# A graph network's attention node stage: place one-hot from VectorE to GpSimd, and VectorE's order within a pass

### Which function is being tuned?

```python
h = jnp.maximum(_layernorm(x, axis=-1), 0.0)
x = x + _L0_gnn_ref(h, edge_index, ...)      # messages by edge type, GRU cell
h = jnp.maximum(_layernorm(x, axis=-1), 0.0)
x = x + _L1_gnn_ref(h, edge_index, ...)      # sum over edges, product with W, relu
h = jnp.maximum(_layernorm(x, axis=-1), 0.0)
x = x + _L2_gnn_ref(h, edge_index, ...)      # attention, softmax over each target's edges
h = jnp.maximum(_layernorm(x, axis=-1), 0.0)
x = x + _L3_gnn_ref(h, edge_index, ...)      # two SAGE convolutions

# the end of the attention layer, which the stage below adds to x
msg = xt[row] * alpha[..., None]
out = jax.ops.segment_sum(msg, col, num_segments=n)
```

### What does the change do?

With `norm`, GpSimd makes the one-hot of a pass, right behind its four window copies of that pass; VectorE's order is then result, shift, statistics instead of places, shift, result, statistics. Without `norm` the order is as it was.

```diff
+        def places(eng, q):
+
+            m, r = divmod(q, 4)
+            eng.wait_ge(l_s[m % 2], places_in(stage, m))
+            if q >= 2:
+                eng.wait_ge(spread_s, N0 + q - 1)
+            eng.tensor_scalar(pl[:, q % 2, :], lr[:, m % 2, r * W:(r + 1) * W], K["row_no"][:, 0:1], None, ALU.is_equal
+                              ).then_inc(hot_s, 1)
...
                 for j in range(GROUP):
                     ins = pool.tensor_copy(tile(win[:, q % 2, :], j), Z[:, bass.ds(at[j], P)])
                 ins.then_inc(win_s, 1)
+                if norm is not None:
+                    places(pool, q)
 
         @block.vector
         def _(v):
-            def places(q):
-                m, r = divmod(q, 4)
-                v.wait_ge(l_s[m % 2], places_in(stage, m))
-                if q >= 2:
-                    v.wait_ge(spread_s, N0 + q - 1)
-                v.tensor_scalar(pl[:, q % 2, :], lr[:, m % 2, r * W:(r + 1) * W], K["row_no"][:, 0:1], None, ALU.is_equal
-                                ).then_inc(hot_s, 1)
-
...
-            places(0)
+            if norm is None:
+                places(v, 0)
             for q in range(Q + 2):
-                if q + 1 < Q:
-                    places(q + 1)
-                if norm is not None and 0 <= q - 2 < Q:
-                    scale(q - 2)
+                if norm is None and q + 1 < Q:
+                    places(v, q + 1)
                 if 0 <= q - 1 < Q:
                     result(q - 1)
-                    if norm is not None:
+                if norm is not None:
+                    if 0 <= q - 2 < Q:
+                        scale(q - 2)
+                    if 0 <= q - 1 < Q:
                         stats(q - 1)
```

### Where does the old version spend its time?

One profiled execution on the slowest core, in us unless ns is written; L12 is line 12 of the kernel. 1 busy time (PEld: TensorE's weight loads), 2 busy tenths in 40 slices (PEclk: granted clock), 3 DMA queues, 4 the chain that ended last, 5 costly groups with the idle time before them and its releaser, 6 DMA issues. The chain is left out here.

```text
span 3704.9 us, 68816 instructions
## 1 busy us (share of the span) xinstructions
PE 2833.9 (76%) x17690; PEld 2231.1 (60%) x17690; DVE 2281.5 (62%) x8230; ACT 1925.4 (52%) x4321; POOL 2441.0 (66%) x3592
## 2 busy tenths in 40 slices
PE   6887999999995778999444444266556779989899
PEld 4664555555554777888423333165456779967799
DVE  7775666666664446999311111788996665656655
ACT  9994666566564555888322222026884335633233
POOL 6775999999986773444577776044446775577655
PEclk9998999999997999999655555568998999999999
DMA  2223444444435877777111111006897878999999
GB/s 70 62 53 94 137 138 140 137 134 140 139 108 175 246 249 234 242 236 239 41 26 27 26 27 24 4 1 233 311 308 229 257 251 293 327 320 355 321 312 318
DMA packets 414679, 646.76 MB, mean 175 GB/s; under 512 B 77941, under 2 KB 132034, under 8 KB 414290
## 3 DMA queue, kind: packets, MB, share of 16 engines
q1 hardware_dynamic: 376658, 577.66, 46.4%
q0 software_dynamic: 37632, 64.70, 7.0%
HBM read 358.62 MB, written 257.80 MB: 166 GB/s over the span
## 5 line engine op out<-in xcount | busy, mean ns | idle before, releaser
L838 POOL DMA_INDIRECT e_rows<-h,src_row x392 | 400.3, 1021 | 119.4 <-issue 116.3
L1661 POOL COPY s_win<-sums 128x128 f32 x784 | 198.8, 298 | 173.8 <-PE s_pW L1765 150.2
L639 ACT ACTIVATE gru_h<-gru_x,gru_nm,gru_rs 128x128 f32<-128x128 f32 x392 | 161.6, 483 | 284.9 <-DVE gru_nm L589 284.9
L1299 DVE BATCH_NORM_STATS2 gat_bn<-gat_rows_in 128x6 f32<-128x128 f32 x196 | 42.8, 281 | 415.2 <-DMA gat_rows_in<-x,src_row 415.2
L916 ACT ACTIVATE e_side_T<-e_pT 128x512 f32<-128x512 f32 x196 | 106.7, 594 | 365.3 <-PE e_pT L965 361.3
L871 DVE TENSOR_TENSOR sums<-sums,e_pS 128x128 f32 x588 | 169.6, 288 | 195.3 <-PE e_pS L957 118.9
L1092 POOL COPY gin_win<-sums 128x128 f32 x392 | 139.5, 399 | 224.3 <-PE gin_pW L1214 212.5
L1367 PE MATMUL gat_pT<-ident,gat_h 128*128 128x128 f32 x196 | 54.6, 434 | 299.1 <-ACT gat_h L1334 299.1
L957 PE MATMUL e_pS<-e_hot,e_rows 128*128 128x128 f32 x1176 | 174.8, 294 | 127.5 <-DMA e_rows<-h,src_row 95.1
L1285 POOL DMA_INDIRECT gat_rows_in<-x,src_row x196 | 195.8, 999 | 85.7 <-issue 59.4
L172 POOL DMA_INDIRECT e_rows<-in_x,src_row x196 | 200.0, 1021 | 71.6 <-issue 59.1
(11 more groups left out here) (324 smaller groups left out, 9141.0 us busy)
## 6 DMA issues: line engine op xcount, KB each, us to landing
e_side_rows<-h SPq DMA_DIRECT2D x196, 256.0 KB, 4.4
gru_x<-in_x SPq DMA_DIRECT2D x98, 256.0 KB, 2.8
gru_win<-sums SPq DMA_DIRECT2D x392, 64.0 KB, 1.9
x<-gru_x SPq DMA_DIRECT2D x98, 256.0 KB, 2.2
h<-gru_h SPq DMA_DIRECT2D x98, 256.0 KB, 2.0
q<-e_side_out SPq DMA_DIRECT2D x98, 256.0 KB
gin_x<-x SPq DMA_DIRECT2D x98, 256.0 KB, 3.6
gin_q<-q SPq DMA_DIRECT2D x98, 256.0 KB
```

The lines of the kernel that those rows point to most:

```text
L639: ins = act.activation(tile(h1[:, o, :], j), tile(x[:, q % IN, :], j), ACT.Relu, bias=nm[:, c % 2, 1, j:j + 1], scale=rs[:, c % 2, 1, j:j ...
L838: pool.indirect_dma_start(g[:, k * GROUP + j, :], None, table, bass.IndirectOffsetOnAxis(K["src_row"][:, i:i + 1], 0), bounds_check=NODES_ ...
L1661: ins = pool.tensor_copy(tile(win[:, q % 2, :], j), Z[:, bass.ds(at[j], P)])
```

### How long did it take before?

| | before |
|---|---|
| time, median of 3 runs | 3702.41 us (3700.22 to 3704.49) |
| profiled execution: time, span | 3706.74 us, 3704.9 us |
| busy PE | 2833.9 us (76%) |
| busy VectorE (DVE) | 2281.5 us (62%) |
| busy ScalarE (ACT) | 1925.4 us (52%) |
| busy GpSimd (POOL) | 2441.0 us (66%) |
| DMA | 646.76 MB, mean 175 GB/s |

### Did it help?

About level: a run takes 0.48% more time than it did.

The changed kernel took 3719.49 us (median of 5, 3717.24 to 3723.70) against 3702.41 us before: ratio 1.0048, 95% interval [1.0036, 1.0059], so about 17 us slower, where 12 us off had been forecast and 3707 us was the upper end of the range. Measured again beside the experiments, the kernel before took 3697 to 3705 us in 26 of 38 runs and 3712 to 3722 us in the other twelve, for a reason that no trace shows; the ratios of the experiments take all of them, and so lie lower than the medians do. The profiled execution after took 3717.24 us with a span of 3714.9 us. Attention's node stage runs from its first load of x to its last store of h from 2522.1 to 2814.4 us, and ran from 2521.7 to 2799.5 us before: 14.5 us longer. The other stages lie within five microseconds of each other between the two profiles, whose spans differ by 10.0 us.

What follows compares the result with a forecast made beforehand. ScalarE's loop, GpSimd and the transfers, near 2.4 to 2.5 us, were to bound a pass, imperfectly meshed at 2.62 us; 0.12 x 98 = 12 us off gives 3691 us, range 3678 to 3707.

Steps and rivals of the forecast that it cites:

- relief of VectorE: In attention's normalising node stage, the one-hot leaves VectorE and the deviation hides behind the result's sum: 2.1 to 2.3 us a pass.
- wait for the variance: ScalarE's idle time in each normalising pass until VectorE delivers the variance, 0.27 us, forecast to go.
- ScalarE's own loop: ScalarE's cycle in a normalising pass, claimed as the next bound once its 0.27 us wait goes: 2.51 us.
- price of the one-hot on GpSimd: Added GpSimd time per normalising pass for one instruction over 512 columns, estimated at 0.9 to 1.3 us.
- GpSimd's work: GpSimd's need in a normalising pass, 1.22 us plus the one-hot: 2.1 to 2.5 us, with waiting for PE besides.
- list of bounds: Limits on a normalising pass: ScalarE's loop 2.51 us, transfers 2.4 us, GpSimd 2.1 to 2.5 us.
- poor meshing: Three bounds near 2.4 to 2.5 us don't mesh perfectly, so 2.62 us a pass; a perfect fit gives 22 us.
- way named for the other side: One-hot from bytes costs 2.07 us, GpSimd bounds at 3.29 us a pass, adding 54 us: 3756 us; chance of slower 0.17.

### Why was the prediction wrong?

The main cause, shown: the change lengthened a ring that runs through the sync engine's queue. The load of the place bytes, one in four passes, waits for the last reader of its buffer, the one-hot. A store of h stands behind that load in the same queue. ScalarE waits until that store has landed before it can reuse one of three h buffers; its deviation and window copy, the spread and the one-hot four passes later follow. The ring takes 11.42 us for four passes in the trace, 2.86 us a pass against 2.75 before. One more buffer at either of two of its links removes the loss: with a third place buffer the changed kernel took 3684.4 us instead of 3719.5, with a fourth buffer for h 3685.9 us. Moving the one-hot to GpSimd alone, without VectorE's new order, took 3717.1 us; the new order alone, with the one-hot left on VectorE, 3694.4 us. The stage itself, from its first load of x to its last store of h, took 277.8 us before and 292.3 in the changed kernel, and with the third place buffer 254.7, with the fourth h buffer 257.4.

- **The relief of VectorE came as forecast.** It was to need 2.1 to 2.3 us a pass and the wait for the variance was to go. VectorE's busy share from 2560 to 2760 us fell from 0.94 (188.8 of 200 us) to 0.76, about 2.2 us of a pass, and ScalarE's wait for the variance, 16.6 us before from 2560 to 2780 us, is not among the waits after. ScalarE's own loop, put at 2.51 us, was shorter still: between two passes that nothing holds up its normalising instructions start 2.29 us apart:

```profile
2650.81 1.65 ACT L1740 ACTIVATE gn_h<-gn_x,gn_nm,gn_rs 128x128 f32<-128x128 f32 x4
...
2653.10 1.65 ACT L1740 ACTIVATE gn_h<-gn_x,gn_nm,gn_rs 128x128 f32<-128x128 f32 x4
```

- **The price of the one-hot on GpSimd was mis-sized.** 0.9 to 1.3 us had been estimated from two other GpSimd instructions; it measured 1.56 us, against 0.45 us on VectorE in the median before (least, median and most in ns):

```profile
L1671 DVE TENSOR_SCALAR gn_hot<-gn_place,row_no x98: 452/454/560, 2525.8 to 2788.9; 128x512 f32<-128x512 uint8 x98
```

The Trainium skill, "GPSIMD Engine Reference", section "3.1 Elementwise — side-by-side cycle accounting", gives 769 ns as a best case for a tight loop over 512 elements; this comparison of bytes, at 1.56 us, took twice that. But GpSimd's work came to 2.48 us a pass all the same, within the 2.1 to 2.5 us that had been allowed, since its four copies took 1.00 us a pass (75.8 us in 76 passes) where they had taken 1.26 (101.2 us in 80 passes). With the third place buffer and a one-hot of 1.62 us the kernel is 18 us faster than before. The price matters because it sits in the ring.
- **The step that failed was the list of bounds.** The pass was put at 2.62 us, from three bounds near 2.4 to 2.5 us (ScalarE's loop, GpSimd's work, the transfers) and a little for poor meshing. The instruction that moved is awaited by two others, the spread and the place load. The forecast has GpSimd wait for TensorE, but no load that waits for GpSimd: the ring through the queue was put at nothing, without a reason, and it measured 2.86 us a pass. The ring holds the one-hot once in four passes, so 1.56 - 0.45 = 1.11 us more adds 0.28 us a pass. By the same sum the ring was 11.42 - 1.11 = 10.3 us before, 2.58 us a pass (an estimate), below the 2.69 us at which the kernel before runs once the third place buffer has taken the ring out. With a one-hot of 0.9 to 1.3 us the ring would stand at 2.69 to 2.79 us (an estimate, not run), so even the assumed price would have given no gain to speak of.
- **The trace before showed it.** From 2560 to 2780 us the sync queue waited 49.6 us for the one-hot, ahead of 20 place loads, and ScalarE 8.8 us for stores of h, in 16 of 80 passes:

```profile
SPq L1627 <- DVE gn_hot L1671: 49.6, 20, 2.9
...
ACT gn_h L1735 <- DMA h<-gn_h: 8.8, 16, 1.3
```

Twelve of these 16 waits are of 0.2 to 0.6 us, and most lie about 11 or 22 us apart, that is four or eight passes. A short wait with that rhythm points to a second loop that is nearly as long as the one that binds. Without it (the kernel before with a third place buffer) the time was 3699.0 instead of 3702.4 us, ratio 0.9981 with an interval of 0.9964 to 0.9998, so it was all but hidden then.
- **The way named for the other side was not the one.** It had GpSimd as the bound at 3.29 us a pass and 3756 us. GpSimd stood idle 29 of 200 us in the changed kernel, waiting for the spread. The price did come out above the estimate, but once the ring is cut, a one-hot of 1.62 us is fast enough.
- **What the trace adds to the ring.** The mean spacing of place loads was 11.65 us, 0.23 above the round that was read out. In some rounds TensorE's products behind the long wait were slow (next but one section). With the one-hot on GpSimd and VectorE's old order, where the granted clock was 0.98 instead of 0.93, the mean spacing was 11.52 us (21 from 2543.70 to 2785.72 us), so the slow products are probably a small part of the loss. How much of the 0.23 us they make was not tried.

### What carries over to other kernels?

When an instruction moves to a slower engine, follow all that waits for its end, above all loads that reuse its input buffer: in a queue that issues in order, such a load holds up every store behind it, and a store that lands late stops whoever waits for its buffer. A loop over n passes costs a pass its length divided by n, so write down its sum beside the engines' busy times before trusting the largest of these. A short wait that recurs once in n passes can mark such a loop, and one more buffer at one of its waits is the cheap cut: here 34 to 35 us off the changed kernel, at either of the two that were tried.

### What did the runs show of the hardware?

- **GpSimd and VectorE side by side.** GpSimd's one-hot took 1.56 us in the changed kernel and a mean of 1.63 with the third place buffer. Its copy of 128 columns took a mean of 358 ns before (median 293, single ones up to 602), 293 in the changed kernel and 361 with the third place buffer; VectorE's small instruction for the shift took 210 ns before and 367 with the third buffer. What runs beside them differs in the three; no run isolates which instruction slows which.
- **The clock of TensorE behind a wait.** In the changed kernel its granted clock was 0.94 of full speed from 2560 to 2780 us, against 0.99 before. In the timeline of the kernel after, the spread at 2739.67, behind 1.90 us of idle time, took 2.08 us instead of 1.16; from 2735 to 2745 us the clock reads 0.83, a mix of its two levels, 1.2 and 2.4 GHz:

```profile
2739.67 2.08 PE L1780 MATMUL gn_pB<-gn_zr,gn_hot 128*128 128x128 f32 x8 [1.90 <-ACT gn_zr L1725]
...
2745.16 1.16 PE L1780 MATMUL gn_pB<-gn_zr,gn_hot 128*128 128x128 f32 x8
```

The idle time comes first there and the slow product behind it, but not every long wait is followed by one: the spread at 2659.35 took 1.16 us behind 1.42 us of idle time. With the third place buffer the longest wait of a product from 2560 to 2760 us is 0.8 us, against 2.5 in the changed kernel, and the clock reads 1.00. The spread is a link of the ring, so a slow one lengthens its round.
